# A dense two-layer perceptron kept as its rank-64 factors instead of multiplied-out weights, and nine loads spread over six steps

**Profiler page.** The page is one execution under the profiler, slowest core; times in us unless marked ns, Lnnn a source line. Parts: engine busy times, 40 slices in busy tenths (PEclk is TensorE's granted clock), DMA queues, the critical chain, the costliest instruction groups (busy, mean ns, idle before and its releaser), DMA issues.

```text
span 688.3 us, 16681 instructions
## 1 busy us (share of the span) xinstructions
PE 607.7 (88%) x5877; PEld 398.9 (58%) x5877; DVE 450.4 (65%) x1346; ACT 408.2 (59%) x718; POOL 302.3 (44%) x478
## 2 busy tenths in 40 slices
PE   3997888888988888888768788999999999999997
PEld 2743434344444444334325556677667999999993
DVE  4869788889899877878705698777762222222227
ACT  3332668677777787767665565776424565555550
POOL 4332334334353615222403468766770554545452
PEclk9999799999999999999989999999999999999999
DMA  9651233434354443432731501211236788778879
GB/s 198 193 179 54 82 118 119 128 102 155 129 172 131 145 127 133 141 103 88 217 131 55 151 32 55 83 52 59 64 114 181 232 222 240 212 238 226 233 211 330
DMA packets 85842, 100.40 MB, mean 146 GB/s; under 512 B 13808, under 2 KB 67736, under 8 KB 85664
## 3 DMA queue, kind: packets, MB, share of 16 engines
q1 hardware_dynamic: 76608, 86.53, 42.0%
q0 software_dynamic: 4544, 9.45, 3.8%
q10 hardware_dynamic: 4608, 3.35, 1.9%
HBM read 59.89 MB, written 37.31 MB: 141 GB/s over the span
## 4 chain that ended last, share of the span: by engine, by line
PE 56%; DVE 18%; issue 7%; DMA 7%; ACT 5%; SPq 5%; POOL 2%; ACTq 0%; POOLq 0%; DVEq 0%
PE ps_r L1580 9%; PE ps_pv L1372 8%; DVE row_max L1785 8%; PE ps_s L1570 8%; PE ps_r L1310 4%; PE ps_s L1460 4%; PE ps_r L1315 3%; PE ps_s L1355 2%; PE ps_pv L1452 2%; DMA arena<-slots_d 2%; PE ps_r L1474 2%; DMA rec_rows<-rec_d 2%; PE ps_s L1207 2%; ACT arena L1120 1%; PE ps_s L1285 1%
## 5 line engine op out<-in xcount | busy, mean ns | idle before, releaser
L1785 DVE TENSOR_REDUCE row_max<-ps_r 128x1 f32<-128x384 f32 (+3 forms) x384 | 211.4, 595 | 38.6 <-PE ps_r L1315 35.7
L1027 ACT ACTIVATE arena<-ps_s 128x1024 f32<-128x1024 f32 (+1 forms) x192 | 168.6, 882 | 74.0 <-PE ps_s L1355 72.1
L998 POOL DMA_INDIRECT y_d<-arena,target x78 | 74.8, 959 | 87.4 <-DVE arena L1988 75.2
L1372 PE MATMUL ps_pv<-arena 128*32 128x512 f32 (+3 forms) x1024 | 92.1, 457 | 0.0
L1310 PEld LDWEIGHTS ps_r<-ident_h,later_q 64*128 64x128 bf16 x768 | 24.4, 94 | 112.5 <-DVE row_max L1785 70.9
L1984 DVE TENSOR_TENSOR arena<-ps_r,arena_early 128x256 f32<-128x256 f32 x39 | 16.6, 424 | 106.0 <-PE ps_r L1580 106.0
L1310 PE MATMUL ps_r<-ident_h,later_q 64*128 64x64 bf16 (+1 forms) x768 | 48.9, 204 | 35.9 <-DVE row_max L1785 35.1
L952 POOL DMA_INDIRECT slots_d<-arena,slots x64 | 65.7, 1026 | 18.6 <-issue 17.7
L1315 PE MATMUL ps_r<-arena 48*128 48x384 bf16 (+3 forms) x512 | 69.2, 303 | 0.0
L1355 PE MATMUL ps_s<-arena 51*128 51x256 bf16 (+3 forms) x512 | 69.0, 304 | 0.0
L1580 PEld LDWEIGHTS ps_r<-arena 128*128 128x128 f32 x480 | 58.2, 192 | 1.5
(11 more groups left out here) (244 smaller groups left out, 1115.1 us busy)
## 6 DMA issues: line engine op xcount, KB each, us to landing
arena<-in_ew SPq DMA_DIRECT2D x30, 514.0 KB
ctx_d<-ctx_raw SPq DMA_DIRECT2D x32, 256.0 KB, 2.2
arena<-q_d SPq DMA_DIRECT2D x64, 96.0 KB, 2.7
arena<-k_d SPq DMA_DIRECT2D x64, 96.0 KB, 2.7
arena<-slots_d SPq DMA_DIRECT2D x39, 132.0 KB, 2.9
arena_early<-in_ew SPq DMA_DIRECT2D x9, 514.0 KB
arena<-y_d SPq DMA_DIRECT2D x8, 512.0 KB, 6.3
k_d<-arena_early SPq DMA_DIRECT2D x8, 384.0 KB, 3.0
```

Of the source, the lines that this page charges most:

```text
L998: pool.indirect_dma_start(y_d[:], bass.IndirectOffsetOnAxis(ap=target[:, k, c:c + 1], axis=0), res[:, k, c, :], None).then_inc(put[k], 16)
L1027: act.activation(dst, src, ACT.Exp, scale=SCALE).then_inc(exp_done, 1)
L1372: mm = pe.matmul(ps_pv[32 * j:32 * j + 32, kt * P:S], v_sb[b % 2][:, kt, GROUPS * j + g, :], probs[:, p % 2, at:at + length], start=(kt == ...
L1785: dve.reduce_max(row_max[:, m % 2, js[0] % 2, j:j + len(js), i], src, AXIS.X).then_inc(max_taken, 1)
```

**Starting point.**

| what | measured |
|---|---|
| median of three runs | 689.77 us |
| profiled execution: own time / span | 690.04 us / 688.3 us |
| busy: PE, DVE, ACT, POOL | 607.7, 450.4, 408.2, 302.3 us |
| window 340 to 350 us | PE busy 3.29 us, granted clock 0.80, DMA share 0.63 |
| window 350 to 360 us | PE busy 9.11 us, granted clock 0.86, DMA share 0.30 |
| window 330 to 340 us | PE busy 9.24 us, granted clock 1.00, DMA share 0.89 |
| nine loads of step 27, issued | 330.15 to 341.16 us |
| four f32 products of 512 columns on the chain (L1460 x8, two parts each) | 3.45 us |
| ScalarE: gelu of one block, table load, copy of 128 x 512 (L1063), relu of one block, scaling of four blocks (L1134) | 0.69, 1.28, 0.60, 0.69, 1.27 us |
| expert tiles, window 525 to 688 us | PE busy 157.33 us of 163 |

**Reference program.**

```python
x = _layernorm(hidden_states, ln1_g, ln1_b)
...                                            # attention: attn_out
h = hidden_states + attn_out
x2 = _layernorm(h, ln2_g, ln2_b)
hmid = jax.nn.gelu(x2 @ fc1_U @ fc1_V + fc1_b, approximate=True)
mlp_out = hmid @ fc2_U @ fc2_V + fc2_b         # fc1_U (128, 64), fc1_V (64, 512), fc2_U (512, 64), fc2_V (64, 128)
return h + mlp_out
...
h = _layernorm(x, axis=-1) * (1 + cb) + sb
normed = h * rsqrt(mean(h * h) + 1e-08) * norm_weight
shared = jnp.maximum(normed @ sw1 + sb1, 0.0) @ sw2 + sb2      # 128 -> 512 -> 128
probs = jax.nn.sigmoid(flat @ router_w.T)                      # top 2 of 8 experts
...
x = x + gb * (shared + routed)
```

**Modification.** The products w_fc1 and w_fc2 are no longer formed. The start copies U of the first layer (twice side by side) and U of the second through TensorE with a unit matrix, and V of both is loaded twice, once for each half of the partitions. In the dense stage fc1_low multiplies by U, ScalarE copies the result (low_of_x), and fc1 multiplies by V with 64 rows to a block, even blocks on the lower and odd ones on the upper half of the rows. fc2_low multiplies the 512 hidden values down to 64, even blocks into the lower and odd ones into the upper half of a bank's partitions (tile_position picks the column half of the array); ScalarE copies it (low_of_hidden), and fc2 multiplies by V over all 128 rows, which adds both halves. fc2 moves behind l1 in the iteration, fc1_low of the next batch and fc2_low stand where it was. keep_busy is gone from iterations 2 to 4. Of step 27's nine loads, x2_t stays, the three rows of gates go to steps 28, 29 and 30, four small ones to 31 and gate_b to 32. Waits on small_copied fall from 4 to 3, and the part of the work area for fc1_v and fc2_v goes; these hunks are left out.

```diff
@@ -167,10 +167,10 @@
 def layer_order():
 
     order = []
-    for n in range(B + L1_LAG):
-        for name, b in (("F", n), ("L", n - L1_LAG)):
+    for n in range(-1, B + L1_LAG):
+        for name, b, count in (("F", n, NF), ("U", n + 1, 1), ("Z", n, 1), ("L", n - L1_LAG, NF)):
             if 0 <= b < B:
-                order += [(name, b, k) for k in range(NF)]
+                order += [(name, b, k) for k in range(count)]
     return {one: k for k, one in enumerate(order)}
 
 
@@ -277,8 +277,12 @@
         h_sb = sb("h_sb", [P, B * NT, D])
         w_qkv = sb("w_qkv", [P, 3, D])
         w_out = sb("w_out", [P, D])
-        w_fc1 = sb("w_fc1", [P, FF])
-        w_fc2 = sb("w_fc2", [P, NF, D])
+
+        w_low = sb("w_low", [P, 2 * R_MLP + FF // 2 + NF * R_MLP + D])
+        fc1_u = w_low[:, 0:2 * R_MLP]
+        fc2_u = w_low[:, 2 * R_MLP:2 * R_MLP + NF * R_MLP].rearrange("p (k r) -> p k r", r=R_MLP)
+        fc1_v = w_low[:, 2 * R_MLP + NF * R_MLP:2 * R_MLP + FF // 2 + NF * R_MLP].rearrange("p (k d) -> p k d", d=P)
+        fc2_v = w_low[:, 2 * R_MLP + FF // 2 + NF * R_MLP:]
         cols = sb("cols", [P, N_COLS])
         out_bias = sb("out_bias", [P, D])
         fc2_bias = sb("fc2_bias", [P, D])
@@ -441,7 +443,7 @@
 
                 return wide_rows(b)[:, k * D:(k + 1) * D] if b < 2 else mod_sb[:, b, k * D:(k + 1) * D]
 
-            SPLIT_OPS, SMALL, EXPS_OF = 5, 11, (2, 4, 5, 6)
+            SPLIT_OPS, SMALL, EXPS_OF = 5, 9, (2, 4, 5, 6)
 
             late, early = Carve(arena), Carve(arena_early)
             n3x, n3_t = late.take(2, B * NT, ROW), late.take(B * S)
@@ -563,9 +566,13 @@
                     sp.dma_start(x_sb[:, 2 * NT:3 * NT, :], x_tok[:, 2 * NT:3 * NT, :]).then_inc(x_loaded[1], 16)
                     sp.dma_start(out_b_all, a["out_b"].partition_broadcast(P)).then_inc(small_loaded, 16)
                     sp.dma_start(fc2_bias[:], a["fc2_b"].partition_broadcast(P)).then_inc(small_loaded, 16)
-                    for dst, name in ((out_ut, "out_ut"), (out_v, "out_v"), (fc1_ut, "fc1_ut"), (fc1_v, "fc1_v"),
-                                      (fc2_ut, "fc2_ut"), (fc2_v, "fc2_v")):
+                    for dst, name in ((out_ut, "out_ut"), (out_v, "out_v"), (fc1_ut, "fc1_ut"), (fc2_ut, "fc2_ut")):
                         sp.dma_start(dst, a[name]).then_inc(small_loaded, 16)
+                    for half in range(2):
+                        rows = slice(R_MLP * half, R_MLP * half + R_MLP)
+                        blocks = a["fc1_v"].rearrange("r (k t d) -> t r k d", t=2, d=P)
+                        sp.dma_start(fc1_v[rows], blocks[half]).then_inc(low_loaded, 16)
+                        sp.dma_start(fc2_v[rows], a["fc2_v"]).then_inc(low_loaded, 16)
 
                     sp.wait_ge(mod_copied, 1)
                     sp.wait_ge(mod_ready, 1)
@@ -714,13 +721,16 @@
                             sp.wait_ge(mod_stored, 32)
                             sp.wait_ge(after_stored, 16 * DEEP)
                             sp.dma_start(x2_t[:], after_d[0:DEEP].rearrange("b p s -> p b s")).then_inc(x2_loaded[0], 16)
-                            for k, at in enumerate((2, 3, 4)):
+                        for k, at in enumerate((2, 3, 4)):
+                            if n == EARLY_STEP + 1 + k:
                                 sp.dma_start(gate_rows[:, :, k * D:(k + 1) * D], mod_d[:, at * D:(at + 1) * D].partition_broadcast(P))\
                                     .then_inc(dense_loaded, 16)
+                        if n == EARLY_STEP + 4:
                             sp.dma_start(router_t[:], a["router_t"]).then_inc(dense_loaded, 16)
                             sp.dma_start(shared_w1[:], a["sw1"]).then_inc(dense_loaded, 16)
                             sp.dma_start(shared_w2[:], a["sw2"]).then_inc(dense_loaded, 16)
                             sp.dma_start(sb2_all[:], a["sb2"].partition_broadcast(P)).then_inc(dense_loaded, 16)
+                        if n == EARLY_STEP + 5:
                             sp.dma_start(gate_b[:], mod_d[:, 5 * D:6 * D].partition_broadcast(P)).then_inc(dense_loaded, 16)
                         if n == MOD_STEP:
                             sp.wait_ge(mod_ready, 4)
@@ -731,7 +741,7 @@
 
                     def load_rows(b):
 
-                        wait(sp, layer_filled, LAYERS["F", b - DEEP, NF - 1] + 1)
+                        wait(sp, layer_filled, LAYERS["U", b - DEEP, 0] + 1)
                         wait(sp, after_stored, 16 * (b + 1))
                         sp.dma_start(x2_t[:, b % DEEP], after_d[b]).then_inc(x2_loaded[b - DEEP + 1], 16)
 
@@ -1088,8 +1098,8 @@
                         if n == SMALL_STEP:
                             act.wait_ge(small_done, 1)
                             act.activation(w_out[:], ps_s2[:, 0, 0:D], ACT.Copy).then_inc(small_copied, 1)
-                            act.activation(w_fc1[:], ps_s2[:, 2, :], ACT.Copy).then_inc(small_copied, 1)
-                            act.activation(w_fc2[:].rearrange("p k d -> p (k d)"), ps_s2[:, 3, :], ACT.Copy).then_inc(small_copied, 1)
+                            act.activation(w_low[:, 0:2 * R_MLP + NF * R_MLP], ps_s2[:, 2, 0:2 * R_MLP + NF * R_MLP], ACT.Copy)\
+                                .then_inc(small_copied, 1)
                         if has:
                             exp_unit(n, 3)
                         if 0 <= n + LAG - 1 < NG:
@@ -1114,11 +1124,21 @@
                         step(n)
 
                     def gelu(b):
-                        wait(act, fc2_done, b)
+                        if b > 0:
+                            act.wait_ge(layer_filled, LAYERS["Z", b - 1, 0] + 1)
                         for k in range(NF):
                             act.wait_ge(layer_filled, LAYERS["F", b, k] + 1)
                             act.activation(hidden[:, k, :], ps_s2[:, LAYERS["F", b, k] % 4, :], ACT.Gelu_apprx_tanh,
                                            bias=col("fc1_b", k)).then_inc(layer_emptied, 1)
+
+                    def low_of_x(b):
+                        act.wait_ge(layer_filled, LAYERS["U", b, 0] + 1)
+                        act.activation(x_low[:], ps_s2[:, LAYERS["U", b, 0] % 4, :], ACT.Copy).then_inc(layer_emptied, 1)
+
+                    def low_of_hidden(b):
+                        act.wait_ge(layer_filled, LAYERS["Z", b, 0] + 1)
+                        wait(act, fc2_done, b)
+                        act.activation(hidden_low[:], ps_s2[:, LAYERS["Z", b, 0] % 4, :], ACT.Copy).then_inc(layer_emptied, 1)
 
                     def squares(b):
                         for i in range(NT):
@@ -1144,10 +1164,13 @@
                         act.wait_ge(capped_ready, b + 1)
                         act.activation(score[:], capped[:], ACT.Exp, scale=-1.0).then_inc(exped, 1)
 
+                    low_of_x(0)
                     for n in range(0, B + L1_LAG):
                         if real(n):
                             gelu(n)
                         if n == 0:
+                            low_of_x(1)
+                            low_of_hidden(0)
                             for late_step in range(MERGE, MERGE + 3):
                                 step(late_step)
                         if real(n - 2):
@@ -1155,8 +1178,12 @@
                             act.activation(n3_t[:, S * (n - 2):S * (n - 1)], ps_s1[:, 0, :], ACT.Copy, scale=col("norm_w")).then_inc(n3t_out, 1)
                         if real(n - 2):
                             exp_scores(n - 2)
+                        if n > 0 and real(n + 1):
+                            low_of_x(n + 1)
                         if real(n - 1):
                             squares(n - 1)
+                        if n > 0 and real(n):
+                            low_of_hidden(n)
                         if n == B:
                             n3_of(n - 1)
                         if real(n - L1_LAG):
@@ -1234,13 +1261,16 @@
                         pe.wait_ge(w_qkv_ready, 6)
                         pe.wait_ge(h_ready, 2 * NT)
                         pe.matmul(ps_s2[:, 0, 0:D], out_ut, out_v, start=True, stop=True)
-                        pe.matmul(ps_s2[:, 2, :], fc1_ut, fc1_v, start=True, stop=True)
+                        unit = ident[0:R_MLP, 0:R_MLP]
+                        pe.matmul(ps_s2[:, 2, 0:2 * R_MLP].rearrange("p (k r) -> p k r", r=R_MLP), fc1_ut,
+                                  unit.unsqueeze(1).to_broadcast([R_MLP, 2, R_MLP]), start=True, stop=True)
                         for k in range(NF):
-                            mm = pe.matmul(ps_s2[:, 3, k * P:(k + 1) * P], fc2_ut[:, k * P:(k + 1) * P], fc2_v, start=True, stop=True)
+                            at = 2 * R_MLP + R_MLP * k
+                            mm = pe.matmul(ps_s2[:, 2, at:at + R_MLP], fc2_ut[:, k * P:(k + 1) * P], unit, start=True, stop=True)
                         mm.then_inc(small_done, 1)
 
                     def bias_product():
-                        pe.wait_ge(small_copied, 4)
```

(43 more changed lines are left out.)

**Estimate beforehand.** The prediction took the chain that ends last as the bound, not the 163 us of expert tiles: 689.8 - 8 (loads) - 2 (start) - 2 (dense stage) = 678 us, 80% range 670 to 685.

**Outcome.** Slower: a run takes 1.3% more time than it did.

The kernel with the change took 699.1 us (median of ten runs, 695.32 to 702.83), the kernel before 689.4 us on the same chip: ratio 1.0134, 95% interval 1.0105 to 1.0164. It is slower by 1.3%, 9.7 us of medians, and outside the predicted range. Ratios and their intervals are worked out from the fast executions alone, so they differ a little from the ratios of the medians, which take in all timed runs.

A forecast was written before the change was run, and what follows sets the result against it.

The forecast's parts named there:

- The loads: Sync queue's nine loads from 330.59 us: spreading them returns 6.4 us and some 3 us of clock, minus 1.5 us: -8 us.
- The start: Start of the kernel: two shrinking product sets of 2.00 and 1.71 us become unit-matrix products of about 1.4 us: -2 us.
- Products in halves overlap: Dense stage on TensorE: f32 column tiles run side by side; second U in pairs of column halves takes 1.73 us.
- The way to slower that the prediction named: Dense stage: halves do not overlap, factors cost 8.7 instead of 7.1 us per batch, kernel 694 us; chance of slower 0.04.
- the circle of a batch: Dense stage: 10 us on TensorE plus 6.2 us on ScalarE, 16.2 us per batch, falling to 15.2 us; the stage gives -2 us.
- lateness: Dense stage: second layer ends behind the shared one, VectorE's 12.37 us per batch start from it; scores and ScalarE's copies follow late.
- nothing for the filler and the clock: Dense stage: no charge for the filler products that go, since the early batches stand on VectorE.

**Why the prediction was wrong.**

The forecast was 678 us, 12 us faster; the change made the kernel 9.7 us slower (699.1 against 689.4 us).

**Main cause.** The larger part of the loss is products that ran at half clock behind waits which the change opened; the smaller part is a longer loop. The yardstick is the time from the router product of iteration 2 of the dense stage to that of iteration 8, six iterations. It took 103.63 us after and 89.09 us before, 14.5 us more. The change saves TensorE's time where TensorE was one link of a serial loop, so what it saved became waiting: in the fifth of the six iterations TensorE's idle time rose from 0.4 us of 16.2 to 3.1 of 19.6. There, after a wait of 1.65 us ahead of the router, the granted clock averaged 0.53 over 3.5 us, and fc2_low (the hidden values times the second layer's U) took 3.53 us in place of 1.94. Over the six iterations the router, fc2_low and U (the input times the first layer's U) took 9.8 us longer than the same products at full clock. With products that nothing reads put into those waits, and nothing else changed, the six iterations took 95.02 us: 8.6 of the 14.5 us came back. The filler that the change took out of iterations 2 to 4 is the smaller part of that: put back alone, it gives 3.4 us in one trace. With the second layer put ahead of the shared first layer as well, the six iterations took 91.23 us and the kernel 686.37 us, against 688.15 us of before: 3.8 us are the order. The last 2.1 us against before are the factors' own path and the filler's time, which were not parted. Against the 14.5 us, and 1.2 us more behind the six iterations, stand 7 to 9 us of head start from the loads and the start.

**The loads: mechanism right, size too large.** The prediction took back 8 us by the nine loads that one step issued together. Spread over six steps in the kernel before and nothing else changed, they gave 683.87 us against 687.1, 3.3 us. TensorE's wait of 6.42 us for the row maxima did go (0.83 us left) and the clock of 0.80 rose to 1.00, but the stretch that held them shrank by 4.4 us only, from 30.4 to 26.0 us; ScalarE was busy for 9.31 of 10 us of it then, which points to the next limit without proving it.

**The start: about right, but part of what was won there is not its products.** It was put at 2 us, with the products by a unit matrix at 1.4 us in place of 3.71. At the pace of the products before they take 2.3 us (31.06 to 33.38 in the changed kernel with only the second layer moved ahead, where the granted clock was 0.50), so their own gain is 1.4 us; where the products around them ran fast they took 1.25. The projection behind them starts at 33.38 us in that kernel and at 36.90 before, 3.5 us earlier, but 2.1 us of it come from unchanged products ahead of them, which took 1.95 and 1.02 us there and 3.59 and 1.87 before. In the kernel with all waits at the router filled these were slow again, and the projection started at 35.57 us, 1.3 us earlier than before. What sets their pace was not shown.

**Products in halves overlap: right.** Four products of 512 columns take 1.99 us with 64 rows each and 1.94 us in column halves, and 3.60 us whole; the forecast had 1.73 for either. The Trainium skill says that such halves can share the array, in "TensorEngine Tiling (Array Packing)", When to Use Tiling: a contracted dimension of 64 allows two row tiles and a free dimension of 64 on the left side two column tiles. The trace agrees, with a factor of 1.8 to 1.9. The way to slower that the prediction named, halves one after another at 694 us (1.6 us in each of eight batches is 12.8 us and not the 12 it used, so nearer 695), did not happen. The kernel got slower by another way.

**The step that failed: the circle of a batch.** The prediction put the time of one batch in the dense stage, a circle over TensorE and ScalarE, at 15.2 us in place of 16.2, by taking the second layer's 3.67 us off and adding U and fc2_low, and gave a batch 0.6 us back. It saw that the second layer now ends behind the shared one and that VectorE starts from it, and called this lateness. It is a loop of its own: the router waits until VectorE has given the tokens of the batch before their slots, VectorE is there 7.6 us after the second layer, and with the second layer last, all that TensorE does from the router on stands in the same loop. That makes 0.91 (second layer) + 7.6 (VectorE) + 1.03 (router) + 0.96 (U) + 1.87 (fc2_low) + 1.98 (half of the shared second layer) + 3.44 us (shared first layer), 17.8 us, and 17.9 us were measured at full clock where 16.2 were before. Before, VectorE had written the slots 3.9 us ahead of the router's start; after, it stood idle for 5.90 us until the second layer ended. With the second layer ahead of the shared first layer, the 3.44 us leave that loop and the one over ScalarE limits again, but it had not got shorter either: U 0.96, fc2_low 1.87 and the second layer 0.89 us are 3.7 us, what the old second layer took, and that loop ran at 16.45 us at full clock. So no order tried had a gain in the circle to give.

**The second step that failed: nothing for the filler and the clock.** The change also removed the filler, products in iterations 2 to 4 that nothing reads. The prediction took that as free, since the early iterations stand on VectorE. They do, and that is why TensorE waits there: 4.11 and 5.73 us ahead of the routers of iterations 3 and 4. The granted clock was 0.88, 0.71 and 0.80 over the three iterations from the router of iteration 2 on, where before it was 1.00, 1.00 and 0.90. The slow products that follow (router 1.85 for 1.03, U 2.05 for 1.10, fc2_low 3.68 for 1.94 us) are links of the loop. The Trainium skill says of the clock's two levels, in "TensorE: Matmul & The Clock Gate", What's actually happening: the array runs at 1.2 or at 2.4 GHz, depending on how busy it has recently been. The traces agree, with 0.53 of full speed over 3.5 us behind a wait and 1.00 over the same products, with fc2_low at 1.94 us, where the wait was filled.

**What to carry to other kernels.**

Before work is taken off an engine that looks full, follow the chain through one whole iteration and write down every loop that passes through it, with the waits of the others in it; moving a producer behind other work puts that work into its consumer's loop. Time saved on TensorE in a loop that others close becomes waiting, and waiting can cost the clock of the very products that are in the loop: look at the granted clock of each iteration, and compare with the waits filled before the idea is given up. Try the parts of a mixed change alone: the spread loads gave 3.3 us by themselves (683.87 against 687.1 us), which the rest of this change hid.

**What the runs showed of the hardware that was not expected.**

- In the changed kernel two iterations with the same waits ahead of the router (1.65 and 1.64 us) met different clocks: in the first, U followed the router and fc2_low took 3.53 us, with a granted clock of 0.53 over 3.5 us; in the second, which has no U, fc2_low took 1.94 us at 1.00. No single wait before the fall was longer than 1.7 us.
- Adding 1.9 us of unused products to each of six iterations, and to three of them twice, made the kernel faster: with the waits at the router filled, the kernel with the second layer behind the shared first layer took 692.95 us and the one with it ahead 686.37 us; without any filler they took 699.1 and 699.07 us.
- That order of two blocks was worth nothing that showed (699.1 and 699.07 us) while the clock dipped, and 6.6 us with the waits filled.
- Durations and the recorded clock can disagree: the start's products by the unit matrix took 2.32 us with a granted clock of 0.50 in one trace and 1.25 us with 1.00 in two others, and in the trace of the kernel with all waits filled and the changed order they took 2.32 us with 1.00 recorded.
- A load that spreads gate rows over all partitions was issued in 0.39 us when alone in its step, and the third of three in a row held the sync queue for 4.37 us before.
